# Two row maxima ahead of the verdict read, a verdict begun before the pick, and ScalarE work put in another order

### What does this kernel compute?

```python
dots = jnp.einsum('bhid,bhjd->bhij', q, k) * scale         # 16 heads, 4 x 512 rows each
topk_vals, _ = jax.lax.top_k(dots, k_top)                  # k_top = 51
dots = jnp.where(dots >= topk_vals[..., -1:], dots, mask_value)
attn = jax.nn.softmax(dots, axis=-1)
out = jnp.einsum('bhij,bhjd->bhid', attn, jax.nn.relu(v))
...
sim = jnp.einsum('bhid,bhjd->bhij', q, k) * SCALE          # cross-attention, no cut
attn = jax.nn.softmax(sim, axis=-1)
```

### What was edited?

In self-only periods VectorE runs the first two `top` in front of `read_ok`. `judge` does its first three operations on the counts before it waits for `found`, and only the last behind it. On ScalarE the last two counts against cut 1 come behind the copies of the turned cross tiles, and the first exponential of group g + 1 comes ahead of the last two copies of turned self tiles.

```diff
--- before.py
+++ after.py
@@ -472,7 +472,9 @@
             def judge(g):
 
                 j = g % RING
-                alone(pool, found_ready, g + 1)
+                pool.wait_ge(below_step, 4 * GT * g + 10)
+                if g:
+                    pool.wait_ge(ok_ready, g)
                 TS(p_tmp[:, 4, :], cut_sum[:, j, :], 2.0 / CUT, float(T), ALU.mult, ALU.add).then_inc(ok_step, 1)
                 pool.wait_ge(ok_step, 3 * g + 1)
                 TT(p_tmp[:, 5, :], p_tmp[:, 4, :], sides[:, j, 2, :], ALU.add).then_inc(ok_step, 1)
@@ -481,6 +483,7 @@
                 pool.wait_ge(ok_step, 3 * g + 3)
                 if g:
                     pool.wait_ge(ok_summed, g)
+                alone(pool, found_ready, g + 1)
                 TT(row_ok[:], p_tmp[:, 4, :], found[:, j, 0, :], ALU.mult).then_inc(ok_ready, 1)
 
             def biased(res, bias, source):
@@ -977,10 +980,13 @@
                     after(act, ss_ready, TP * m)
                     nc.scalar.copy(qs_high[:], bank_a[:]).then_inc(qs_high_ready, 1)
                 if cut is not None:
-                    for i in range(GT):
-                        count(cut, 1, i)
+                    count(cut, 1, 0)
+                    count(cut, 1, 1)
                 if crossing is not None:
                     copy_turned_cross(2 * crossing)
+                if cut is not None:
+                    count(cut, 1, 2)
+                    count(cut, 1, 3)
                 b = p - SORT + 1
                 if 0 <= b < B - 1:
                     copy_x2(b, pt)
@@ -999,6 +1005,8 @@
                 if crossing is not None:
                     exp_cross(2 * crossing + 1, 0)
                     exp_cross(2 * crossing + 1, 1)
+                if soon is not None:
+                    exp_self(soon, 0)
                 if old is not None:
                     copy_turned_self(old, 2)
                     copy_turned_self(old, 3)
@@ -1010,7 +1018,6 @@
                     for q in range(DC):
                         nc.scalar.copy(x1_T[:, q, :], pt[q][:]).then_inc(nt_copied, 1)
                 if soon is not None:
-                    exp_self(soon, 0)
                     exp_self(soon, 1)
                 if k is not None:
 
@@ -1392,6 +1399,10 @@
 
                     dve.wait_ge(px_ready, TP * (n + 1))
                     nc.vector.reciprocal(invx[:, n % 2, :], sumx[:, n % 2, :]).then_inc(invx_ready, 1)
+                alone_self = new is not None and crossing is None
+                if alone_self:
+                    top(new, 0)
+                    top(new, 1)
                 if old is not None:
                     read_ok(old)
                 if old is not None:
@@ -1401,7 +1412,7 @@
                 n = cross_pair(p - 1)
                 if n is not None:
                     rest_of_q(bank_a, qx_low, qx_high, qkx_ready, qx_high_ready, n + 1)
-                if new is not None:
+                if new is not None and not alone_self:
                     top(new, 0)
                     top(new, 1)
                 if crossing is not None:
```

### Where does the old version spend its time?

One profiled execution on the slowest core, in us unless ns is written; L12 is line 12 of the kernel. 1 busy time (PEld: TensorE's weight loads), 2 busy tenths in 40 slices (PEclk: granted clock), 3 DMA queues, 4 the chain that ended last, 5 costly groups with the idle time before them and its releaser, 6 DMA issues.

```text
span 1984.9 us, 36191 instructions
## 1 busy us (share of the span) xinstructions
PE 1542.5 (78%) x9826; PEld 1052.6 (53%) x9826; DVE 1471.0 (74%) x3706; ACT 1506.8 (76%) x3759; POOL 304.4 (15%) x1060
## 2 busy tenths in 40 slices
PE   4566566666888888878888888888768989888991
PEld 2344343544455555545555555455435656556891
DVE  3888989888899999879889888798974323452525
ACT  4888878887899998878899988888955444554670
POOL 1111111111111111111111111111100000030116
PEclk8677778787899999979999999899879999999996
DMA  3000000000001000000010001000000024211334
GB/s 109 9 14 11 9 19 15 12 9 25 19 18 28 20 20 17 25 25 17 18 38 20 20 18 35 15 18 12 20 9 12 22 88 164 89 60 41 102 101 129
DMA packets 58210, 71.90 MB, mean 36 GB/s; under 512 B 6288, under 2 KB 51088, under 8 KB 57744
## 3 DMA queue, kind: packets, MB, share of 16 engines
q1 hardware_dynamic: 54928, 61.11, 10.1%
q0 software_dynamic: 3072, 8.39, 1.4%
HBM read 50.47 MB, written 19.01 MB: 35 GB/s over the span
## 4 chain that ended last, share of the span: by engine, by line
PE 34%; issue 23%; DVE 20%; ACT 16%; POOL 3%; DVEq 2%; DMA 1%; ACTq 0%; POOLq 0%; SPq 0%
PE sc L585 5%; PE bank_b L755 5%; PE bank_a L576 4%; PE ox_ps L599 4%; ACT side_unused L872 4%; PE pt L591 4%; DVE next L1100 3%; DVE ps_sb L1135 3%; DVE below L1089 3%; ACT s_sb L864 3%; PE sc L840 2%; DVE neg_max L1144 2%; ACT px_sb L895 2%; ACT side L876 2%; ACT ps_T L901 2%
## 5 line engine op out<-in xcount | busy, mean ns | idle before, releaser
L872 ACT ACTIVATE side_unused<-s_sb,neg_cut 128x512 bf16<-128x512 f32 x512 | 366.9, 741 | 2.1 <-POOL neg_cut L470 2.1
L1144 DVE TENSOR_REDUCE neg_max<-sc 128x1 f32<-128x512 f32 x256 | 163.9, 681 | 140.4 <-PE sc L585 140.4
L591 PE MATMUL pt<-ident,ps_sb 128*128 128x128 f32 x1024 | 154.1, 296 | 105.1 <-ACT px_T L907 59.6
L1135 DVE SCALAR_TENSOR_TENSOR ps_sb<-s_sb,found,ps_sb 128x512 f32<-128x512 f32 x256 | 181.4, 745 | 72.5 <-ACT ps_sb L885 37.9
L895 ACT ACTIVATE px_sb<-sc,neg_max 128x512 f32<-128x512 f32 x256 | 174.9, 696 | 60.6 <-DVE neg_max L1144 60.0
L864 ACT ACTIVATE s_sb<-sc 128x512 f32<-128x512 f32 x256 | 152.2, 610 | 88.2 <-PE sc L585 87.6
L591 PEld LDWEIGHTS pt<-ident,ps_sb 128*128 128x128 f32 x1024 | 120.2, 150 | 155.7 <-issue 95.7
L876 ACT ACTIVATE side<-s_sb,neg_cut 128x512 bf16<-128x512 f32 x256 | 185.0, 737 | 18.2 <-POOL neg_cut L454 18.0
L907 ACT COPY px_T<-pt 128x512 f32<-128x512 f32 x256 | 140.6, 609 | 64.2 <-PE pt L591 62.6
L885 ACT ACTIVATE ps_sb<-s_sb,neg_top 128x512 f32<-128x512 f32 x256 | 173.2, 739 | 0.0
L591 PE MATMUL pt<-ident,px_sb 128*128 128x128 f32 x1024 | 150.9, 290 | 26.6 <-ACT px_sb L895 19.5
(11 more groups left out here) (224 smaller groups left out, 3232.3 us busy)
## 6 DMA issues: line engine op xcount, KB each, us to landing
ws_pair<-w_self SPq DMA_DIRECT2D x96, 128.0 KB, 2.0
wx_pair<-w_cross SPq DMA_DIRECT2D x96, 128.0 KB, 2.0
x_pages<-blank SPq DMA_DIRECT2D x3, 1664.0 KB, 14.2
x_page<-x_pages SPq DMA_DIRECT2D x39, 128.0 KB, 2.1
y_rows<-y_page SPq DMA_DIRECT2D x39, 128.0 KB, 1.7
w_gu<-w_gate_up SPq DMA_DIRECT2D x8, 512.0 KB, 4.9
x_T<-xT SPq DMA_DIRECT2D x4, 512.0 KB, 3.9
x_res<-x SPq DMA_DIRECT2D x4, 512.0 KB, 4.1
```

What stands on the lines that cost most here:

```text
L591: last = nc.tensor.transpose(bank[:, c * P:(c + 1) * P], probs_tile[:, c * P:(c + 1) * P], ident[:])
L872: ins = nc.scalar.activation(side_unused[:, i, :], s_sb[:, j, i, :], ACT.Sign, bias=neg_cut[:, j, c, i:i + 1], scale=1.0, accum_out=sides[ ...
L1135: nc.vector.scalar_tensor_tensor(out=ps_sb[:, i, :], in0=s_sb[:, g % RING, i, :], scalar=found[:, g % RING, 1, i:i + 1], in1=ps_sb[:, i, : ...
L1144: nc.vector.tensor_reduce(neg_max[:, k:k + 1], sc[h][:], AX.X, ALU.max, negate=True).then_inc(max_ready, 1)
```

### How long did it take before?

| What | us or share |
|---|---|
| median of 3 runs | 1984.24 us |
| the profiled execution: its time / its span | 1986.69 / 1984.9 us |
| busy over the span: PE, DVE, ACT, POOL | 78%, 74%, 76%, 15% |
| 100 to 450 us (self-only): DVE / ACT / PE busy of 350 us, granted clock | 304.27 / 290.44 / 221.53 us, 0.78 |
| 560 to 1400 us (both kinds): DVE / ACT / PE busy of 840 us, granted clock | 734.15 / 761.19 / 715.62 us, 0.96 |
| DVE waiting for the verdict sum (line 1118), 100 to 450 us | 24.4 us, 17 times |
| the same, 560 to 1400 us | 36.9 us, 23 times |
| PE waiting for the turned cross tiles' copy (line 907), 560 to 1400 us | 51.7 us, 35 times |

### Did it help?

Slower: a run takes 2.8% more time than it did.

The changed kernel takes 2039.40 us (median of 4 runs, 2033.65 to 2040.66) against 1984.32 us before: a ratio of 1.0276, 95% interval 1.0253 to 1.0300, some 55 us slower. The forecast was 1992 us, between 1964 and 2014.

What follows compares the result with a forecast made beforehand. VectorE was taken as the fullest engine in self-only periods, idle for the verdict sum; no single bound was named for periods with both kinds. Terms of 0 to +5 us and +7 us on 1984.32 us led to 1992 us, between 1964 and 2014.

Steps and rivals of the forecast that it cites:

- The early tops: Self-only periods, VectorE: about 0.45 us lost in each of 12 even, at most 0.39 won in 12 odd; 0 to +5 us.
- The earlier verdict: Self-only periods: claimed to change nothing at the even boundary, since scores gate the verdict sum there.
- the moved self exponential: ScalarE, periods with both kinds: its move ahead of two copies that waited for nothing, worth about nothing.
- The exposed cut move: 39 periods with both kinds: about 0.7 us exposed each, some 27 us of ScalarE time, a quarter to a third counted: +7 us.
- the wait for the second cross exponential: TensorE, periods with both kinds: this wait, 1.00 us, takes most of the removed 1.09 us wait for the copy.
- the wait of 2.08 us: VectorE ahead of an even self-only period, waiting for the verdict sum; claimed that the early tops cannot fill it.
- the odd boundary's gain: Self-only periods: at most 0.39 us won in each of 12 odd ones; TensorE's later value product may eat it.
- the odd wait of 0.39 us: VectorE's wait for the verdict sum ahead of an odd self-only period; claimed that two early tops can fill it.
- The rival named: 39 periods with both kinds: half a microsecond off each, plus odd boundaries' 5 us, near 1960 us; chance of faster 0.31.

### Why was the prediction right in direction and wrong in size?

The main cause of the 55 us: in the periods that hold self and cross groups, the copies of the turned cross tiles were moved ahead of the last two counts against cut 1. With this order undone the changed kernel took 1995.97 us instead of 2039.40; made alone in the kernel before, it took 2022.70 us instead of 1983.52. It costs 39 to 43 us, in two ways: it exposes a wait of ScalarE for GpSimd, and it joins two waits of TensorE to one behind which the clock falls. The early tops of the self-only periods cost 13.2 us (1995.97 us with them, 1982.77 us without), which makes 52 to 57 us together. The earlier verdict with the moved self exponential costs nothing that can be measured in the whole time (ratio 0.9988, 0.9972 to 1.0004).

**The exposed cut move.** The prediction said that the moved copy had hidden GpSimd's cut move, for which ScalarE's count against cut 2 waits, and that its new place exposes about 0.7 us a period, some 27 us of ScalarE's time. That held: 26.7 us in 38 waits, 0.94 or 0.95 us in nearly all even periods and 0.46 us in odd ones. The step that failed is the price, "ScalarE had idle time elsewhere in these periods, so I count a quarter to a third: +7 us". With other ScalarE work put into that gap the kernel took 2014.14 us: 25.3 us came back by the medians, 18.9 us between the two profiled executions. The edit also brings that work forward, and the clock fell a little less often with it; neither was taken apart from the filled gap. The 19 even periods, whose waits sum to 17.9 us, became 16.0 us shorter, the 19 odd ones with 8.7 us of waits only 3.1 us. So nearly the whole price was paid in the even periods. There ScalarE's idle time lay elsewhere (over the stage before, 48.2 us of it behind waits for TensorE's scores), and the exposed wait stood in front of the second cross exponential, for which TensorE's next self scores wait. Four even periods ran at full clock before and after; they grew by 0.90 to 0.98 us each. Windows of an odd period, 41, and of two even ones, 44 and 54 (us, then busy us and instructions of TensorE, its weight loads, VectorE, ScalarE, GpSimd, then granted clock, DMA share, GB/s), before:

```profile
881.80:904.25 22.45, 19.39 (x148) 12.69 (x149) 21.32 (x52) 21.32 (x55) 2.00 (x10) 1.00 0.07 19
...
953.45:976.98 23.53, 21.01 (x131) 13.79 (x132) 20.59 (x52) 21.39 (x56) 5.42 (x17) 1.00 0.07 18
...
1187.89:1211.42 23.53, 20.99 (x131) 13.78 (x132) 20.58 (x52) 21.37 (x56) 3.25 (x16) 1.00 0.09 23
```

and after:

```profile
905.10:927.55 22.45, 19.30 (x148) 12.59 (x149) 21.32 (x51) 21.22 (x55) 2.00 (x10) 1.00 0.07 21
...
978.87:1003.33 24.46, 20.97 (x131) 13.80 (x132) 20.65 (x53) 21.40 (x56) 4.90 (x14) 1.00 0.06 17
...
1225.58:1251.60 26.02, 22.89 (x131) 15.14 (x132) 20.64 (x52) 22.06 (x57) 3.03 (x15) 0.89 0.12 31
```

Period 44 grows by 0.93 us, as much as ScalarE's wait of 0.94 us, at a clock of 1.00. Period 54 was as long as period 44 before; it grows by 2.49 us, and its clock is 0.89. Period 41 does not grow at all, and neither does the other odd period that ran at full clock in both kernels (57). Their wait of 0.46 us came mostly out of idle time that ScalarE had there before, 0.34 and 0.37 us of waiting for VectorE's row maximum ahead of the same exponential. ScalarE's timeline of period 41, before:

```profile
901.38 0.69 ACT L895 ACTIVATE px_sb<-sc,neg_max 128x512 f32<-128x512 f32 x1 [0.34 <-DVE neg_max L1144]
```

and after, where only the wait for the cut move is left:

```profile
923.36 0.72 ACT L879 ACTIVATE side<-s_sb,neg_cut 128x512 bf16<-128x512 f32 x1 [0.46 <-POOL neg_cut L454]
```

So idle time of ScalarE paid for the wait in these two odd periods, as the prediction had assumed, and not in the even ones.

**The clock, which the prediction left out.** It said rightly that TensorE's wait for the copy would go and that the wait for the second cross exponential would take most of it over. It put no price on that. The copies' wait fell from 56.8 to 5.6 us in these periods, the exponential's rose from 43.0 to 106.3 us: in even periods two waits of about 1 us each and the exposed 0.94 us became one of 3.1 us. Of 37 waits at this place 25 were longer than 2.5 us, against 5 of 33 before, and behind 23 of the 25 the granted clock fell, at once or within the scores and transposes that follow. Behind the 40 shorter waits of the two kernels it did not. The stage's mean granted clock went from 0.96 to 0.93. That TensorE's speed itself was at stake is shown by the kernel that does more: with 2 us of matmuls repeated inside that wait in the even periods, the clock was 0.96 again and the time 2024.74 us, 14.7 us less. The self scores of one period took 0.79 us behind a wait of 3.12 us, and in the same period before 0.51 us behind one of 1.00 us. The Trainium skill, "TensorE: Matmul & The Clock Gate", section "HAM oscillation — how this bites in real kernels", describes a kernel whose waits between bursts of matmuls, there for DMA, throttle the engine so that the next burst starts at half rate; this trace agrees, with a clock of 0.50 in the scores behind the wait of 3.12 us.

**The early tops.** Predicted were 0 to +5 us: they can't fill the wait of 2.08 us at even boundaries, since they need ScalarE's copies of the scores that also gate the verdict sum. That held: in place of the verdict's wait VectorE had one of 3.53 us for those copies. The size was off: 13.2 us. Its premise that VectorE's idle time in these periods is the wait for the verdict sum held for about half of it, 24.4 of 45.7 us between 100 and 450 us. The prediction counted 0.45 us of loss at an even boundary, the delay of the tops' start; with the tops the periods that end at one were about 1.0 us longer. The later read holds TensorE's value product back, whose wait for the read rose from 10.1 to 33.3 us in some 300 us of self-only periods. The prediction expected this chain only to eat the odd boundary's gain. That gain was not the tops' to have either: the earlier verdict by itself removes the odd wait of 0.39 us, and without the tops the self-only periods ended 6.2 us earlier than in the kernel before. In that one execution the stage with both kinds was 6.1 us longer, so the whole time shows no gain.

**The rival named.** The prediction named a way to the other side: if TensorE's wait for the turned cross copies ends last, the time ends near 1960 us. The wait went and the kernel became slower, so another wait ended later at the same place.

**Open.** With the gap filled and TensorE's wait filled at once the kernel took 2006.04 us, 10 us above the old order of counts; that rest was not taken apart. The two fillings alone gave 25.3 and 14.7 us, together 33.4 us, so the two costs overlap and their shares are not sharp. That the tops' 13.2 us come by the value product was read from the traces, not isolated by a run.

The Trainium skill, "Perfetto Trace Analysis", section "Identifying the Most-Contended Engine", takes the engine of highest occupancy as the one to improve. Among VectorE, ScalarE and GpSimd, which it judges by occupancy, that is ScalarE here, 830.91 of 915 us. Its busy time after is 836.08 us, while the stage grew by 41 us: the trace bears out that ScalarE mattered, but what changed was mostly its idle time, by the order of its work.

### What carries over to other kernels?

An instruction that stands between two dependent ones of the same engine may be what hides a round trip through a slow engine; before it is moved, look whether the one behind it waits in stages that lack it. If that wait stands ahead of what another engine is waiting for, look in each kind of period at what the engine waited for just before that point: here 0.94 us counted in full where nothing stood there (0.93 us of growth), and 0.46 us cost nothing where a wait of 0.34 us did. In the first case idle time elsewhere in the stage did not pay for it. When a wait of TensorE is removed, look at the next wait: two short ones joined to a long one cost the clock here, and a little repeated work in it made the kernel faster.

### What did the runs show of the hardware?

Repeating 2 us of matmuls in each of 20 periods made a kernel 14.7 us faster, with the granted clock back at 0.96 from 0.93: TensorE was busy 808.8 us in the stage instead of 799.9, and the stage took 944.5 us instead of 956.3. The length of the wait ahead of the self scores went with the fall of the clock, though not without exception. In the changed kernel the clock fell behind every wait of 3.1 us or more, in the scores or the transposes that followed, and behind two of four waits of 2.79 us. In the kernel with the new order of counts alone one wait of 3.12 us was spared, and in the one with the repeated matmuls three waits of 1.62 to 1.65 us were followed by a fall.
